# A recommendation tower on one core: eleven tables picked by TensorE in pairs, the interaction issued in parts

## The edit

Eleven tables are picked instead of nine (table 26 with 1,000 rows and table 0 with 1,250, ten rows to a partition), and 16 are gathered. The picked tables go in five pairs and a single one. The indices are loaded once for all of them, as 11 rows; a matmul with a selecting matrix spreads a table's row over the partitions, and ScalarE copies it out as floats. One instruction of VectorE makes the one-hots of both tables of a pair, all of them on VectorE, in ten buffers. The last table is picked in two halves of the samples, and the first products are issued between its matmuls. The products of each region are issued in two parts, four for a chunk, with pieces of the layers, transposes and picks between them. For the last chunk, the products that need its last four gathered tables are issued on their own behind the others, and the first layer takes its first three tiles of weights before it takes the fourth. The samples' rows and the products lie in another order in SBUF, and the weights w1 and w2 are loaded behind the picks.

```diff
...
-TABLEBUFS = 3
+TABLEBUFS = 4
+HOTBUFS = 10
 HIGHS_FIRST = 4
+HOTS_FIRST = 2
 TILES = 4
-
-PICKED = (3, 4, 7, 8, 12, 13, 16, 19, 20)
+PAIR = 2
+SPLIT_LAST = True
+
+SETS = ((3, 4), (7, 8), (12, 13), (16, 19), (20, 26), (0,))
+PICKED = tuple(t for tables in SETS for t in tables)
...
+    LATE = F - QUADS
...
+    HALF = (F - LATE) // 2
+    WHILE_PICKING = (1, 3, 5, 6, 8)
...
-        embT = sb("embT", [P, CHUNKS, BLOCKS, QUADS, F])
-        pairs = sb("pairs", [P, TILES, B])
+        embT = sb("embT", [P, B, F])
+        pairs = sb("pairs", [P, CHUNKS, TILES, P])
...
-            for i in range(TABLEBUFS):
-                load_picked(i)
-            sp.dma_start(w2_sb[:, :, :], w2).then_inc(s_small, 16)
+            sp.dma_start(ids_int[:, :], ids_picked).then_inc(s_idsp, 16)
+            for i in range(K):
+                load_table(i)
...
+            sp.wait_ge(s_lasthalf, 2)
+            sp.dma_start(w1_sb[:, :, :], w1).then_inc(s_w1, 16)
+            sp.dma_start(w2_sb[:, :, :], w2).then_inc(s_w2, 16)
...
+            def spread(p):
+
+                if p >= 1:
+                    pe.wait_ge(s_wanted, p)
+                for t in range(WIDTH[p]):
+                    last = nc.tensor.matmul(wide[:, t, :], chooser[:, FIRST[p] + t, :], ids_f[:, :],
+                                            start=True, stop=True)
+                last.then_inc(s_spread, 1)
+
+            def pick(p):
+
+
+                def times(part, t, k, start, stop):
+                    return nc.tensor.matmul(acc[:, pick_bank(p, t), :], part[:, p % 2, t, k, :],
+                                            onehot[:, (HOT[p] + k) % HOTBUFS, t, :], start=start, stop=stop)
+
+                if p >= 2:
+                    pe.wait_ge(s_pickout, p - 1)
+                first = HIGHS_FIRST if p == 0 else 1
+                for t in range(WIDTH[p]):
+                    pe.wait_ge(s_high, FIRST[p] + t + 1)
+                    for k in range(first):
+                        if t == 0:
+                            pe.wait_ge(s_onehot, HOT[p] + k + 1)
+                        times(high, t, k, k == 0, False)
+                for t in range(WIDTH[p]):
+                    pe.wait_ge(s_low, FIRST[p] + t + 1)
+                    for k in range(first):
+                        last = times(low, t, k, False, False)
+                        if t == WIDTH[p] - 1:
+                            last.then_inc(s_used, 1)
+                for k in range(first, PER_ROW[p]):
+                    pe.wait_ge(s_onehot, HOT[p] + k + 1)
+                    for t in range(WIDTH[p]):
+                        times(high, t, k, False, False)
+                        last = times(low, t, k, False, k == PER_ROW[p] - 1)
+                    last.then_inc(s_used, 1)
+
+            def pick_last(half, k0, k1):
+
+
+                p = LASTSET
+                cols = slice(half * (B // 2), (half + 1) * (B // 2))
+                if k0 == 0:
+                    pe.wait_ge(s_pickout, p - 1 + half)
+                    for t in range(WIDTH[p]):
+                        pe.wait_ge(s_high, FIRST[p] + t + 1)
+                        pe.wait_ge(s_low, FIRST[p] + t + 1)
+                for k in range(k0, k1):
+                    if half == 0:
+                        pe.wait_ge(s_onehot, HOT[p] + k + 1)
+                    for t in range(WIDTH[p]):
+                        for part in (high, low):
+                            last = nc.tensor.matmul(acc[:, pick_bank(p, t, half), cols], part[:, p % 2, t, k, :],
+                                                    onehot[:, (HOT[p] + k) % HOTBUFS, t, cols],
+                                                    start=(k == 0 and part is high),
+                                                    stop=(k == PER_ROW[p] - 1 and part is low))
+                if k1 == PER_ROW[p]:
+                    last.then_inc(s_lasthalf, 1)
...
+            def gram(c, h, part):
+
                 n = c * REGIONS + h
...
+                columns = LOW + QUADS * tiles_at_once(c)
+                last_group = NG * c + NG - 1
+                if tiles_at_once(c) < TILES:
+                    last_group -= 1
+                if part == 0:
+                    pe.wait_ge(s_lastout, c // 2 + 1)
+                    for bank in range(2):
+                        pe.wait_ge(s_emb[bank], (last_group + 2 - bank) // 2)
+                    if n >= 2:
+                        for e in range(2):
+                            pe.wait_ge(s_pairs[e], n - 1)
+                for g in range(part * (REGION // 2), (part + 1) * (REGION // 2)):
                     for s in range(QUADS):
...
-
...
+                        last = nc.tensor.matmul(products(h, columns)[QUAD * s:QUAD * s + columns, g, :],
+                                                of_sample(c, s, h * REGION + g, 0, columns),
+                                                of_sample(c, s, h * REGION + g, 1, columns + 1), start=True, stop=True)
+                if part == 1:
+                    last.then_inc(s_gram, 1)
+
+            def late_gram(h, part):
+
+                for e in range(2):
+                    pe.wait_ge(s_embend[e], 1)
+                    pe.wait_ge(s_pairs[e], REGIONS * LASTC + h + 1)
+                for g in range(part * (REGION // 2), (part + 1) * (REGION // 2)):
+                    for s in range(QUADS):
+                        last = nc.tensor.matmul(products(h, F - LATE)[QUAD * s:QUAD * s + F - 1, g, :],
+                                                of_sample(LASTC, s, h * REGION + g, 0, F - 1),
+                                                of_sample(LASTC, s, h * REGION + g, LATE, F), start=True, stop=True)
+                if part == 1:
+                    last.then_inc(s_lategram, 1)
...
+            spread(0)
...
+            spread(1)
+            done = 0
+            for p in range(LASTSET):
+                if p >= 1:
+                    spread(p + 1)
+                pick(p)
+                for n in range(done, WHILE_PICKING[p]):
+                    transposes(n)
+                done = WHILE_PICKING[p]
+
+            last_rows = PER_ROW[LASTSET]
+            pick_last(0, 0, last_rows)
+            pick_last(1, 0, last_rows // 2)
+            gram(0, 0, 0)
+            pick_last(1, last_rows // 2, last_rows)
+            gram(0, 0, 1)
+            transposes(8)
+            gram(0, 1, 0)
+            gram(0, 1, 1)
+            transposes(9)
+            gram(1, 0, 0)
+            gram(1, 0, 1)
+            gram(1, 1, 0)
+            gram(1, 1, 1)
+            transposes(10)
+            pe.wait_ge(s_w1, 16)
+            pe.wait_ge(s_small, 48)
+            pe.wait_ge(s_dense, 16 * QUADS)
+            layer1(0, h1_order(0))
+            transposes(11)
+            pe.wait_ge(s_w2, 16)
+            layer2(0, (0, 1))
+            gram(2, 0, 0)
+            layer2(0, (2, 3))
+            gram(2, 0, 1)
+            layer3(0)
+            layer1(1, h1_order(1)[0:2])
+            gram(2, 1, 0)
+            layer1(1, h1_order(1)[2:4])
+            gram(2, 1, 1)
+            layer2(1)
+            transposes(12)
+            layer3(1)
+            transposes(13)
+            layer1(2, h1_order(2))
+            transposes(14)
+            layer2(2, (0, 1))
+            gram(3, 0, 0)
+            layer2(2, (2, 3))
+            gram(3, 0, 1)
+            layer3(2)
+            gram(3, 1, 0)
+            gram(3, 1, 1)
+            last_transposes()
+            late_gram(0, 0)
+            late_gram(0, 1)
+            late_gram(1, 0)
+            late_gram(1, 1)
+            pe.wait_ge(s_moved[LASTC % 2], moved_count(LASTC))
+            for o in h1_order(LASTC):
+                bank_free(LASTC, o)
+                layer1_tiles(LASTC, o, range(TILES - 1))
             for e in range(2):
...
+                pe.wait_ge(s_late[e], REGIONS)
+            for o in h1_order(LASTC):
+                layer1_tiles(LASTC, o, range(TILES - 1, TILES))
+            layer2(LASTC)
+            layer3(LASTC)
...
+            def one_hot(p, k):
+                n = HOT[p] + k
+                if n >= HOTBUFS:
+                    dve.wait_ge(s_used, n - HOTBUFS + 1)
+                nc.vector.tensor_scalar(onehot[:, n % HOTBUFS, 0:WIDTH[p], :], wanted[:, p % 2, 0:WIDTH[p], :],
+                                        rownum[0 if PER_ROW[p] == PER_ROW[0] else 1][:, k:k + 1],
+                                        None, ALU.is_equal).then_inc(s_onehot, 1)
+
+            def split_low(i):
+                p, t = SET_OF[i], i - FIRST[SET_OF[i]]
+                k = PER_ROW[p]
+                dve.wait_ge(s_high, i + 1)
+                if p >= 2:
+                    dve.wait_ge(s_used, HOT[p - 1])
+                nc.vector.tensor_tensor(low[:, p % 2, t, 0:k, :], table[:, i % TABLEBUFS, 0:k, :],
+                                        high[:, p % 2, t, 0:k, :].bitcast(F32), ALU.subtract).then_inc(s_low, 1)
...
```

(202 more changed lines are left out.)

408 lines of the change are left out of this document (130 added, 278 removed).

## The computation

```python
e = jnp.stack([tbl_0[ids[:, 0]], ..., tbl_26[ids[:, 26]]], axis=1)   # (512, 27, 128)
z = jnp.einsum('bnd,bmd->bnm', e, e)[:, i, j]      # i, j = triu_indices(27, k=1)
h = jnp.concatenate([z.reshape(512, -1), dense_ctx], axis=1)         # 351 + 16
h = jnp.maximum(h @ W_top1 + b_top1, 0.0)          # 367 -> 512
h = jnp.maximum(h @ W_top2 + b_top2, 0.0)          # 512 -> 256
y = h @ W_top3                                     # 256 -> 1
```

## Where the time went without the edit

| | before |
|---|---|
| median of 3 runs | 125.13 us |
| time of the profiled execution | 125.28 us |
| its span | 123.4 us |
| mean granted TensorE clock | 0.931 |
| PE busy | 95.1 us (77%) |
| GpSimd (POOL) busy | 77.1 us (62%) |
| VectorE (DVE) busy | 65.8 us (53%) |
| ScalarE (ACT) busy | 62.1 us (50%) |
| HBM read | 13.28 MB |
| largest share in the chain that ended last | POOL, 60% |

### One profiled run, no edit

The page is one execution under the profiler, slowest core; times in us unless marked ns, Lnnn a source line. Parts: engine busy times, 40 slices in busy tenths (PEclk is TensorE's granted clock), DMA queues, the critical chain, the costliest instruction groups (busy, mean ns, idle before and its releaser), DMA issues.

```text
span 123.4 us, 3514 instructions
## 1 busy us (share of the span) xinstructions
PE 95.1 (77%) x1472; PEld 78.1 (63%) x1472; DVE 65.8 (53%) x178; ACT 62.1 (50%) x145; POOL 77.1 (62%) x80
## 2 busy tenths in 40 slices
PE   4922999594879989296988097999679948678793
PEld 4922768382758657073876076999579928677691
DVE  0065448755798884769059707942496140583212
ACT  0009172919799691949138807832484302572121
POOL 3877888878888888877878787877777750000000
PEclk9996579999999999999999965799999995899999
DMA  1899884858576799842112122221212210000000
GB/s 46 175 266 214 204 243 138 227 161 216 147 230 183 189 233 255 213 153 90 56 48 68 44 72 56 61 59 52 61 51 65 54 64 0 5 8 4 6 0 0
DMA packets 6147, 13.63 MB, mean 110 GB/s; under 512 B 2198, under 2 KB 2458, under 8 KB 6004
## 3 DMA queue, kind: packets, MB, share of 16 engines
q1 hardware_dynamic: 3828, 8.69, 26.1%
q0 software_dynamic: 2304, 4.72, 15.1%
HBM read 13.28 MB, written 0.00 MB: 108 GB/s over the span
## 4 chain that ended last, share of the span: by engine, by line
POOL 60%; issue 19%; PE 8%; DMA 5%; DVE 2%; SPq 2%; POOLq 1%
POOL rows L314 60%; PE hid L370 3%; PE gram L363 2%; DMA rows<-in_tbl_dram,idx 2%; SPq L290 2%; DMA pairs<-stage 2%; DMA idx<-in_ids_dram 1%; DVE pairs L193 1%; PE hid L388 1%; PE acc L370 1%; POOLq L95 1%; DVE stage L195 1%; PE tp L396 1%; PE tp L352 0%; DVE h L482 0%
## 5 line engine op out<-in xcount | busy, mean ns | idle before, releaser
L314 POOL DMA_INDIRECT rows<-in_tbl_dram,idx x72 | 76.2, 1058 | 22.7 <-issue 21.6
L334 PE MATMUL acc<-onehot,high 125*128 125x512 f32 x72 | 29.2, 434 | 12.9 <-issue 5.1
L497 DVE TENSOR_SCALAR onehot<-wanted,rownum 125x512 fp32r<-125x512 int32 x63 | 26.0, 482 | 8.2 <-DMA wanted<-in_ids_picked_dram 8.2
L334 PEld LDWEIGHTS acc<-onehot,high 125*128 125x128 f32 x72 | 13.8, 201 | 20.4 <-ACT onehot L577 6.8
L341 PE MATMUL acc<-onehot,low 125*128 125x512 f32 x72 | 26.3, 412 | 0.0
L193 DVE COPY pairs<-gram 27x64 f32<-27x64 f32 x64 | 13.8, 216 | 14.4 <-PE gram L363 13.5
L363 PE MATMUL gram<-embT 128*27 128x26 f32 x1024 | 15.0, 202 | 7.4 <-issue 3.8
L363 PEld LDWEIGHTS gram<-embT 128*27 128x27 f32 x1024 | 12.7, 115 | 10.1 <-issue 8.7
L193 ACT COPY pairs<-gram 27x64 f32<-27x64 f32 x64 | 13.1, 205 | 11.3 <-PE gram L363 10.3
L501 DVE TENSOR_TENSOR low<-table,high 125x1024 fp32r<-125x1024 f32 x9 | 11.1, 1229 | 13.3 <-ACT high L564 13.3
L564 ACT CAST high<-table 125x1024 fp32r<-125x1024 f32 x9 | 9.4, 1048 | 14.7 <-issue 11.5
(11 more groups left out here) (35 smaller groups left out, 61.1 us busy)
## 6 DMA issues: line engine op xcount, KB each, us to landing
table<-in_tbl_dram SPq DMA_DIRECT2D x9, 448.0 KB
wanted<-in_ids_picked_dram SPq DMA_DIRECT2D x9, 250.0 KB
rows<-in_tbl_dram,idx POOLq DMA_INDIRECT x72, 4.8
w_sb<-in_w_dram SPq DMA_DIRECT2D x1, 1024.0 KB, 14.1
w_sb<-in_w_dram SPq DMA_DIRECT2D x1, 512.0 KB, 8.7
table<-in_tbl_dram SPq DMA_DIRECT2D x9, 52.0 KB
pairs<-in_dense_dram SPq DMA_DIRECT2D x4, 8.0 KB
pairs<-stage SPq DMA_DIRECT2D x4, 4.5 KB
```

The lines of the kernel that those rows point to most:

```text
L314: pool.indirect_dma_start(rows[:, c % ROWBUFS, t, :], None, gathered[t], bass.IndirectOffsetOnAxis(ap=idx[:, c, t:t + 1].bitcast(U32), axi ...
L334: nc.tensor.matmul(acc[i % 2][:, :], high[:, i % 2, k, :], onehot[:, i % 2, k, :], start=(n == 0), stop=False)
L497: nc.vector.tensor_scalar(onehot[:, i % 2, k, :], wanted[:, i % TABLEBUFS, :], rownum[:, k:k + 1], None, ALU.is_equal).then_inc(s_onehot, 1)
```

## Expected

Gathers were taken to bound the kernel before, TensorE and the copies after: picks ending between 62 and 67 us, then 54 us, give a span near 118 us; with 1.9 us over the span, about 119.5 us, range 113 to 126.5.

## Measured

New time over old: 1.052, so slower.

The changed kernel takes 131.24 us (median of 4 runs, 129.93 to 132.49) where the kernel before takes 125.47 us (4 runs, 123.62 to 128.0): the ratio is 1.052, 95% interval 1.031 to 1.073. It is slower, by 5.8 us between the medians; 119.5 us was forecast.

A forecast was written before the change was run, and what follows sets the result against it.

The forecast's parts named there:

- GpSimd's gathers bounded the kernel before: Whole kernel before: 72 gathers take 98.9 us, 1.37 us each; eight fewer save 11 us, last gather near 91 us.
- TensorE and the copies take over: With fewer gathers, these set the end; gathers alone would end the kernel near 112 us, the forecast span was near 118 us.
- the picks would end between 62 and 67 us: Picks start near 9.5 us; five pairs take 45 to 51 us, the last table 6 to 8 us more.
- the assumed 0.96 us each: VectorE's picks: eight double-width one-hots per pair at 2 x 0.48 us, plus two low parts at 1.23 us: 10.2 us.
- 54 us follow the picks: TensorE behind the picks: 42 us in four chunks, transposes 5, late products about 2, waits and closing chain about 5.
- about 5 us of waits and closing chain: Behind the picks: waits for copies and the closing chain of layers and store, about 5 us together.
- issuing the products in parts would keep the gaps small: TensorE behind the picks: products issued in parts should fill old waits between regions; no separate size given.
- 2 us of extra products: TensorE behind the picks: the late products add about 2 us.
- The case against itself that the prediction priced at 129 us: One-hots stay 0.96 us, more low clock, late weights; picks end 69 us, 58 follow. Slower by over 2%: chance 0.16.

## Review

### Why the prediction was wrong

**The main cause.** The change lengthened TensorE's stretch behind the last pick, from 62.2 to 68.5 us, while the picks ended only 1.6 us earlier. Three parts of the new order did it. With the last chunk's products issued whole again the kernel took 127.2 us, with chunk 3's first products moved ahead of chunk 2's layer 1 it took 126.6 us, with the weights loaded during the picks 129.2 us, and with all three edits 121.4 us beside 131.0 us for the changed kernel. So the three together account for 9.5 us, more than the whole loss of 5.8 us. The weights' part alone is not clear of the noise, and how much of the 9.5 us is idle time and how much is the lower clock behind it, no run separates.

**That GpSimd's gathers bounded the kernel before, so that eight fewer would take 11 us off: wrong.** The prediction read it from the 98.9 us that the gathers take with their gaps and from TensorE's wait for the last rows at 102.2 us; GpSimd also held 60% of the chain of waits. With eight of the 72 gathers replaced by plain copies, the kernel before took 125.4 us against 124.9 us; its stretch behind the picks shrank by 3.2 us, but its picks ended 2.2 us later. A chain can run through an engine that finishes barely later than another one would: TensorE had 48.5 us of work and 13.8 us of gaps behind the picks, and only 2 to 3 us of the gaps were waits for gathered rows. The prediction did take TensorE for the bound once the gathers are fewer, so this mistake did not move its sum.

**That TensorE and the copies take over: right in the main.** In one trace of the changed kernel the chain of waits is 77% TensorE and has no gather in it. In a second trace GpSimd holds 34% of it, up to 64.6 us, where TensorE waited 2.39 us for a gather that landed late while the weights were loaded; behind that, TensorE and the copies lead there too. **That the picks would end between 62 and 67 us: a little too late.** A pair took TensorE 9.0 us, as summed; a one-hot of both tables took 0.75 us on the mean, and eight in a row 5.4 us, instead of the assumed 0.96 us each. VectorE needed 7.6 us for a pair, so it did not set the pace, and the picks ended at 59.6 us.

**That 54 us follow the picks: this step failed.** They were summed as 49 us of work and about 5 us of waits and closing chain; 68.5 us followed. The work measured 50.4 us, at a mean clock of 0.83; the gaps measured 18.1 us. The sentence that failed is that issuing the products in parts would keep the gaps small. The kernel before already had 13.8 us of gaps in this stretch, and the prediction could have carried them over: 49 and 14 us make 63 us, and behind the 64 us that it took for the picks (its span of 118 us less the 54) that is a time of 129 us. The picks, earlier than that by 4.4 us, hid part of the error. The other 5.5 us of the 68.5 us are new costs: 4.1 us of gaps beyond those 14 and 1.4 us of work beyond the 49. The split of the last chunk was counted as 2 us of extra products; it brought a wait of 2.5 us for the copy of the last transposes and idle gaps of 1.95 and 1.42 us besides, for rows whose gathers had been issued by 89.2 us and, by the median of 2.7 us from issue to landing, were there by about 92 us.

**The case against itself that the prediction priced at 129 us came true in part.** It named one-hots that stay at 0.96 us, late weights and more time at the low clock, with picks that end at 69 us. The low clock came (a mean of 0.83 behind the picks, 0.92 before). The weights did harm by being loaded rather than by being waited for: layer 1 never stood waiting for them, but TensorE stood idle for 4.0 us in the middle of the products while they were loaded, and for 1.3 us at that place where they had been loaded earlier. The slow one-hots and the late picks did not come, so that 129 us lies near the measured 131 us is in part luck.

### What to carry to other kernels

An engine that is in the chain for 60% of the span may be hiding another one that would end nearly as late: before its work is taken away, count the next engine's work and its present gaps in the same stretch, and assume that the gaps stay. Splitting work so that a part need not wait for data pays only if the data are still late afterwards; where the same change makes them early, the split is cost alone (some 3.5 us here). A load that is moved should land in a stretch where the engine in the chain doesn't run many short instructions; here that is read from the gaps (5.4 to 6.4 us with the load there, 3.0 and 4.0 us without), the gain in time being within the noise.

### What the runs showed of the hardware

Runs of small matmuls (128 partitions by 26 columns) stall without any wait that the trace names. The stalls sit at the same place in the program in every version with the same order of work: 70 matmul records (one for each matmul) into chunk 1's products, again 127 later. The first took 4.04, 3.94 and 4.12 us in three traces of versions that load the weights at that time, 2.03 us in a fourth, behind a 2.39 us wait for gathered rows, and 1.29 and 0.84 us in the two versions where the weights had been loaded before. The second took 0.79 to 1.98 us, whether the load was under way or not. A supply of instructions that comes in blocks would do this, but no run tests it; the trace only says "issue", time in which the engine waited for nothing that the profile shows. The Trainium skill, in "Runtime: NRT & Kernel Launch", section "Instruction fetch mechanics", says that an engine's instructions are streamed in blocks by a DMA queue of its own and that crossing a block's boundary is mostly hidden. The page of the profile agrees on the queue (14 packets, 0.23 MB on an instruction queue); if these stalls are such crossings, they are not hidden here.

An idle stretch can be paid for twice. Behind the 4.04 us gap the granted clock was 0.50 from 68.4 to 74.0 us, half of 2.4 GHz, and the next layer 1 took 5.26 us for 32 matmul records, against 3.84 us where the clock stayed whole. Behind the 2.6 us wait for moved rows chunk 2's layer 1 took 5.46 or 5.47 us in three traces, with the clock at 0.50 for some 3 us. In a fourth trace it took 3.84 us behind the same wait of 2.59 us, with the clock at 1.00 throughout. What decides between the two, these runs do not show. The Trainium skill, in "TensorE: Matmul & The Clock Gate", section "HAM oscillation — how this bites in real kernels", describes the same: waits between stretches of matmuls drop TensorE to half its clock. Three traces here agree at that wait, with the numbers above, and one does not.
